# Wide attention: inverse roots of queries and keys in one GpSimd instruction

## The diff under test

The two root instructions of a unit, each over 4 values a partition and each waiting for its own sum, become one over the 8 values that lie side by side. It waits for the sum of the keys, which VectorE makes after that of the queries, and counts 2 on the semaphore that the scalings wait for.

```diff
                 def root(u):
-                    for i in (QUERY, KEY):
-                        wait(pool, qk_normed, count(u, i) - 2)
-                        pool.wait_ge(ssq_made, count(u, i))
-                        pool.tensor_tensor(rnorm[:, i, :], ssq[:, i, :], minus_half[:].to_broadcast([P, QUAD]),
-                                           ALU.pow).then_inc(rnorm_made, 1)
+                    wait(pool, qk_normed, count(u, KEY) - 2)
+                    pool.wait_ge(ssq_made, count(u, KEY))
+                    pool.tensor_tensor(rnorm[:].rearrange("p i h -> p (i h)"), ssq[:].rearrange("p i h -> p (i h)"),
+                                       minus_half[:].to_broadcast([P, 2 * QUAD]), ALU.pow).then_inc(rnorm_made, 2)
```

## The program it belongs to

```python
def rmsnorm(x, g, eps=EPS):
    var = jnp.mean(jnp.square(x), axis=-1, keepdims=True)
    return x * jax.lax.rsqrt(var + eps) * g
...
q = (hidden_states @ Wq).reshape(B, Sq, H, D)
k = (encoder_hidden_states @ Wk).reshape(B, Skv, H, D)
v = (encoder_hidden_states @ Wv).reshape(B, Skv, H, D)
q = rmsnorm(q, gq)
k = rmsnorm(k, gk)
scores = jnp.einsum('bqhd,bkhd->bhqk', q, k) * scale
attn = jax.nn.softmax(scores, axis=-1)
out = jnp.einsum('bhqk,bkhd->bqhd', attn, v)
```

## Where the time went without the edit

| | |
|---|---|
| time, median of 3 | 1017.6 us (1017.17 to 1019.91) |
| profiled execution, its own time | 1018.23 us |
| its span | 1016.5 us |
| TensorE matmul busy | 808.0 us (79%) |
| VectorE busy | 667.3 us (66%) |
| GpSimd busy | 537.8 us (53%) |
| ScalarE busy | 493.1 us (49%) |
| roots of the wide attention | 128 instructions from 436.5 to 881.3 us, 128.4 us busy |
| 450 to 850 us: TensorE, VectorE, GpSimd busy | 354.69, 284.27, 199.45 us, granted clock 1.00 |

### Its profile

One profiled execution on the slowest core, in us unless ns is written; L12 is line 12 of the kernel. 1 busy time (PEld: TensorE's weight loads), 2 busy tenths in 40 slices (PEclk: granted clock), 3 DMA queues, 4 the chain that ended last, 5 costly groups with the idle time before them and its releaser, 6 DMA issues. The chain is left out here.

```text
span 1016.5 us, 21269 instructions
## 1 busy us (share of the span) xinstructions
PE 808.0 (79%) x5992; PEld 670.9 (66%) x5992; DVE 667.3 (66%) x1650; ACT 493.1 (49%) x1107; POOL 537.8 (53%) x822
## 2 busy tenths in 40 slices
PE   2789998835538889388889898888889988966997
PEld 2567676635427777267777777777777777755886
DVE  4578888634226888267667677767766777625884
ACT  2467777502224554145455554545455555514664
POOL 6589988615653554255454544555545445304664
PEclk9989999855559999689999999999999999968999
DMA  3723433374233233200111101110011111001221
GB/s 113 191 93 141 173 120 147 151 279 181 76 127 111 94 95 90 77 14 22 30 34 39 39 29 39 39 38 26 23 39 39 34 34 46 7 6 51 68 77 52
DMA packets 67035, 78.32 MB, mean 77 GB/s; under 512 B 15131, under 2 KB 59423, under 8 KB 66211
## 3 DMA queue, kind: packets, MB, share of 16 engines
q1 hardware_dynamic: 59282, 51.44, 16.1%
q10 hardware_dynamic: 4624, 17.83, 4.4%
q0 software_dynamic: 3072, 8.39, 2.6%
HBM read 42.11 MB, written 35.52 MB: 76 GB/s over the span
## 5 line engine op out<-in xcount | busy, mean ns | idle before, releaser
L1884 POOL TENSOR_TENSOR w_rnorm<-w_ssq,minus_half 128x4 f32<-128x4 f32 x128 | 128.4, 1014 | 24.9 <-DVE w_ssq L1788 21.9
L1652 PE MATMUL w_q_ps<-w_weights,w_xnt 128*128 128x512 f32 x384 | 107.9, 417 | 25.7 <-DVE w_qn L1804 24.6
L1877 POOL TENSOR_TENSOR w_pn<-w_probs,w_rsums 128x256 f32<-128x256 f32 x64 | 39.2, 613 | 154.7 <-DVE w_rsums L1796 154.7
L1707 PE MATMUL w_o_ps<-w_weights,e_weights 128*128 128x256 f32 x768 | 109.8, 294 | 1.4 <-DVE e_weights L1812 1.4
L1707 PEld LDWEIGHTS w_o_ps<-w_weights,e_weights 128*128 128x128 f32 x768 | 98.2, 195 | 1.7 <-DVE e_weights L1812 1.7
L1652 PEld LDWEIGHTS w_q_ps<-w_weights,w_xnt 128*128 128x128 f32 x384 | 67.9, 190 | 47.2 <-DVE w_qn L1804 28.5
L1788 DVE TENSOR_REDUCE w_ssq<-w_squares 128x4 f32<-128x516 f32 x128 | 84.2, 686 | 22.4 <-ACT w_squares L1735 20.2
L1804 DVE TENSOR_TENSOR w_qn<-w_q_ps,w_rnorm 128x512 f32<-128x512 f32 x64 | 44.3, 692 | 69.8 <-POOL w_rnorm L1884 60.0
L1756 ACT CAST e_weights<-w_y_ps 128x512 fp32r<-128x512 f32 x64 | 37.6, 588 | 97.4 <-PE w_y_ps L1696 97.4
L1812 DVE TENSOR_TENSOR e_weights<-w_y_ps,e_weights 128x512 fp32r<-128x512 f32 x64 | 43.8, 684 | 39.8 <-ACT e_weights L1756 39.1
L679 POOL TENSOR_TENSOR n_kb<-n_kt,n_mask 128x512 f32<-128x512 f32 x64 | 64.8, 1041 | 6.2 <-ACT n_kt L516 6.2
(11 more groups left out here) (245 smaller groups left out, 2146.9 us busy)
## 6 DMA issues: line engine op xcount, KB each, us to landing
rows_scratch<-n_zeros ACTq DMA_DIRECT2D x17, 1024.0 KB, 4.5
e_xb<-rows_scratch SPq DMA_DIRECT2D x39, 128.0 KB, 2.1
rows_scratch<-e_yb SPq DMA_DIRECT2D x39, 128.0 KB, 1.7
n_xt<-in_x_dram SPq DMA_DIRECT2D x16, 128.0 KB, 2.3
n_xres<-in_x_dram SPq DMA_DIRECT2D x16, 128.0 KB, 2.1
x_scratch<-n_xres SPq DMA_DIRECT2D x16, 128.0 KB, 1.7
ternary<-x_scratch SPq DMA_DIRECT2D x4, 512.0 KB, 6.1
w_weights_raw<-in_w_wo_dram SPq DMA_DIRECT2D x1, 2048.0 KB
```

Source lines behind the costliest of these rows:

```text
L1652: mm = pe.matmul(q_ps[:], xnt[:, a, k, :], wq[:, b, k, cols], start=(a + b + k == 0), stop=(b == 1 and k == DK - 1))
L1707: mm = pe.matmul(o_ps[:, 0:DIM], y[:, a, h, :], w.product(b, q * QUAD + h), start=(q + h + a + b == 0), stop=(q == NQ - 1 and h == QUAD - ...
L1884: pool.tensor_tensor(rnorm[:, i, :], ssq[:, i, :], minus_half[:].to_broadcast([P, QUAD]), ALU.pow).then_inc(rnorm_made, 1)
```

## Forecast, written ahead of the run

TensorE is busiest in the wide attention but not the only limit: VectorE's program-order scaling waits for the roots. 3.0 us a tile less 0.5, 2.5 x 16 = 40 us, takes 1017.6 to 1057 us, range 1035 to 1074.

## On the chip

The edit cost 3.6% of the run time.

With the one root per unit the kernel takes 1053.02 us (median of 4; 1051.76 to 1062.29) against 1017.97 us before: a ratio of 1.0361, 95% interval 1.030 to 1.0422. The forecast was slower, 1057 us in a range of 1035 to 1074.

The account below looks back on a forecast made before the run.

Parts of the forecast that it names:

- The price of a longer root: On GpSimd: 1014 ns over 4 values and 574 over one, so about 147 ns a value and an estimated 1.6 us for 8.
- the other side's condition: Rival: 8 values cost no more than 4 (1.0 us), TensorE's work hides the later scaling; about 1014 us, faster given 0.04.
- GpSimd's saving: One GpSimd root instruction fewer in each wide-attention unit, saving about 0.4 us a unit.
- The sum over a tile: Wide attention's four units lose 3.0 us a tile, VectorE's other idle time takes back perhaps 0.5; 2.5 x 16 = 40 us.
- +0.6 us in the fetch unit: Behind the fetch of expert rows, the queries' scaling moves from 612.46 to about 613.06, 0.6 us passed on to TensorE.
- +1.2 in the one behind: In the unit after the fetch unit, the scaling moves from 619.29 to 620.5, 1.2 us later, and that delay stays.
- +1 in the third: The third unit, which also carries the layer norm's work on VectorE, should lose about 1 us.
- less 0.5 taken back: VectorE's other idle time takes back perhaps 0.5 of the 3.0 us a tile.
- The fourth unit: VectorE has slack there (gap 0.61 us) and TensorE was the limit, so it loses only 0.2 us.

## Looking back

### Why the prediction was right, and where a step missed

- **The cause.** The change took half of the root instructions away, and cost 35 us (1017.97 to 1053.02) because the root of the queries now starts only behind the sum of the keys and lasts 1.65 us. VectorE works in program order and needs that root next, so it stands still for 1.9 us in every unit but the one behind the fetch of expert rows (the fetch unit), where it had 0.62 us or less. With both, the late start and the longer instruction, its chain is longer than TensorE's work in every unit: TensorE's next projection of queries now starts 0.75 us behind the scaling everywhere, the soonest seen in any run, where in three of four units it had come 1.7 to 2.4 us behind it. Shown: with the late start alone the kernel took 1022.81 us, with a queries' root over 8 values alone 1029.29, with both but still two instructions 1055.93, so the merging as such costs nothing that these runs show. With the root made another 0.63 us longer it took 1097.74.
- **The price of a longer root.** It was forecast that a root has a small fixed part and about 147 ns a value, so 1.6 us for 8. Measured: 574 ns for one value, 1014 for 4, 1649 for 8, 2278 for 12, hence 147 to 159 ns for each value added. This held, and the other side's condition, that 8 values cost no more than 4, did not. The Trainium skill (GPSIMD Engine Reference, section 3.1) puts a two-input elementwise operation at about 2.6 cycles an element at 1.2 GHz, by which 2.2 ns is an estimate; the multiplication of the probabilities agrees, 613 ns for 256 elements, 2.4 ns each. The power took over 60 times as much for each, and the measurement decides.
- **GpSimd's saving is worth nothing.** The forecast named 0.4 us a unit less on GpSimd and gave it no term in the sum. GpSimd was 52 us busier between 461 and 878 us with two roots than with the merged one, at equal intervals (30.75 and 30.72 us a tile).
- **The sum over a tile.** Forecast were +0.6 us in the fetch unit, +1.2 in the one behind, +1 in the third, +0.2 in the fourth, less 0.5 taken back: 2.5 us, times 16, 40 us. Measured in the steady tiles (14 of the 16, from the fifth scaling of the queries on): -0.19, +1.25, +0.92, -0.08, together +1.90. The second and third unit were sized right. The step that missed is the one for the fetch unit: the scaling does come 0.6 us later behind the start of its fetch (5.19 us in place of 4.57), but the fetch starts 0.8 us sooner behind the scaling before it (3.80 in place of 4.61), as VectorE's idle time ahead of the low half of y (the remainder of the attention's mix of the context once ScalarE has copied the high half, for which it had waited 25.5 us between 461 and 878 us) is gone. Of the 3.0 us forecast, about 1.1 us a tile thus came back, not 0.5.
- **The start of the stage.** It was counted like any other tile. Its first four intervals lost 7.7 us (21.50 to 29.16). There was nothing to hide them: in the first three units the projection followed the scaling by 0.75 us before the change already. Part of it is the clock, since with idle matmuls in TensorE's stall the four took 27.89 us. Fourteen steady tiles were forecast at 35 us and lost 26.6; the rest of the stage was forecast at 5 and lost 7.8. The total came out only 4 us too high because two errors partly cancel, which is luck.
- **The size of the slack.** The sum took the delay of a unit as adding up, with a small deduction. The runs show a threshold instead: the late start alone cost nothing in a steady tile (28.82 us with and without it), the longer root alone 0.65 us, both 1.9 us, and a further 0.63 us of root 2.56 us a tile. Before, TensorE set the tile: busy time and its two stalls in the fetch unit fill 414.4 of 417 us. The late start lengthens neither stall, the longer root lengthens one, from 1.52 to 2.16 us, and only both together use up TensorE's reserve in the other units.
- **The fourth unit.** It was forecast that TensorE was the limit in the last unit ahead of the fetch unit, read from VectorE's 0.61 us of idle time, whose row names a transposition on TensorE as the last to end. By the kernel's text the scaling does not wait for that one, but for the root, which ended at the same time:

```profile
602.21 1.01 POOL L1884 TENSOR_TENSOR w_rnorm<-w_ssq,minus_half 128x4 f32<-128x4 f32 x1 [0.55 <-DVE w_ssq L1788]
```

It ends at 603.22, 0.12 us ahead of the scaling. That a later scaling would cost little there was right for another reason: TensorE's next projection came 1.9 us behind it.
- **The clock.** It was not in the prediction. TensorE now stood idle for 2.53 us behind the fetch, its projections fell to the lower of its two levels, 1.2 GHz (granted clock 0.50 from 631.50 to 633.05 us), and the granted clock of the stage fell from 1.00 to 0.95. With idle matmuls put into that stall the clock was 1.00 again, a steady tile took the same 30.7 us and the time did not fall (1055.57 us), because VectorE set the pace. The 1.6 us of longer projections in a tile had taken the place of a wait of 1.4 to 1.5 us for the probabilities.

### What to carry to other kernels

Two instructions that feed an engine one after the other are a pipeline; when they are merged, the first consumer waits for the last producer and for the whole longer instruction. Before merging, ask what each result releases and whether the fixed part saved (here some 0.4 us on an engine that waits anyway) beats the lost overlap plus the added length. Slack is spent once: measure a delay on top of others, not alone, since 3.5 and 10 us apart were 34 us together.

### What the hardware showed that was not expected

- GpSimd's power costs about 155 ns for each value a partition, from 574 ns for one value to 2278 ns for 12.
- How long TensorE stood idle does not by itself tell whether its clock falls. Idle for 2.53 us behind the fetch in the kernel after, it ran the next projection in 2.63 us; idle for 2.57 us in the same place with two roots, it ran it in 1.67 us, and that stage had a clock of 0.99. The two kernels took 1053 and 1056 us. With the longer root alone both happen in one run: idle for 2.15 us, TensorE was granted 0.56 in the projections from 501.54 us; idle for 2.16 us, 1.00 from 560.56 us. The Trainium skill (TensorE: Matmul & The Clock Gate, Part 1) says that the gate is set "based on how busy the PE has been recently"; the run with the filler matmuls agrees, 0.95 to 1.00. What tells the other cases apart was not tried.
